# Filler matmuls in TensorE's early waits, and ternary weights made from two signs

## What was changed

A GpSimd memset fills a [128, 512] bf16 tile with ones. `fill(bank, n)` issues n matmuls of 128 by 128 weights against 512 columns of that tile into a PSUM bank whose contents nobody reads. It is called after the first embed, after the two early rounds, and in the first two attention steps.

The ternary weights were made on VectorE in two instructions each, a comparison with the negative threshold and a comparison with the positive one less the first. Now ScalarE writes sign(w - t) and sign(w + t) as bf16 into tiles that are free by then, and VectorE joins them by min(max(sign(w - t), 0), sign(w + t)). The VectorE order at the end changes: the reduction `sum_dots` and `norm_mid(1)` come ahead of the ternary instructions, and `weigh` of the last tile ahead of `ternary_2`.

```diff
+            def fill(bank, n):
+                for _ in range(n):
+                    nc.tensor.matmul(bank, filler[:, 0:P], filler[:], start=True, stop=True)
...
             pe.wait_ge(ones_set, 3)
+            pe.wait_ge(filler_set, 1)
             embed(0, range(C))
+            fill(ps_w[:, 0, :], 12)
             for r in range(EARLY):
                 count(r)
                 embed(1, range(3 * r, 3 * r + 3))
                 total(r)
+                fill(ps_w[:, 0, :], 3)
...
                 if 0 in rr:
                     total(rr[0])
+                if s == 0:
+                    fill(ps_o[:, :], 10)
                 if 1 <= s < TILES - 1:
                     project(s + 1, range(1 if s == 1 else 2, 5))
+                if s == 1:
+                    fill(ps_o[:, :], 10)
...
                 spread(s, range(0, at))
+                if s < 2:
+                    fill(ps_o[:, :], 4)
                 if 2 in rr:
                     count(rr[2])
...
+            def signs_w1(half):
+                if half == 0:
+                    act.wait_ge(ffn_in, 16 * N_FFN)
+                    act.wait_ge(select_step, 13)
+                cols = hid_half(half)
+                for i, edge in enumerate((below, above)):
+                    nc.scalar.activation(w1signs[:, i, :, cols], w1t_sb[:, :, cols], ACT.Sign, bias=edge(0, HALF))\
+                        .then_inc(w_signed, 1)
+
+            def signs_w2():
+                for i, edge in enumerate((below, above)):
+                    nc.scalar.activation(w2signs[:, i], w2f_sb[:], ACT.Sign, bias=edge(1)).then_inc(w_signed, 1)
...
             take_yT(0)
+            signs_w1(0)
+            signs_w1(1)
+            signs_w2()
             spread_beta()
...
+            nc.gpsimd.memset(filler[:], 1.0).then_inc(filler_set, 1)
...
             def ternary_1(half):
-                dve.wait_ge(tern_step, 2 * half + 1)
+                dve.wait_ge(w_signed, 2 * (half + 1))
                 cols = hid_half(half)
-                nc.vector.scalar_tensor_tensor(w1q[0:HALF, :, cols], w1t_sb[:, :, cols], above(0, HALF),
-                                               w1neg[:, :, cols], ALU.is_gt, ALU.subtract).then_inc(tern_step, 1)
+                nc.vector.scalar_tensor_tensor(w1q[0:HALF, :, cols], w1signs[:, 0, :, cols], 0.0, w1signs[:, 1, :, cols],
+                                               ALU.max, ALU.min).then_inc(tern_step, 1)
...
             aggr_mid(s - 1)
-            negatives_1(0)
-            ternary_1(0)
-            negatives_1(1)
-            ternary_1(1)
             sum_dots(s)
             norm_mid(1)
+            ternary_1(0)
             invert_att(s)
+            ternary_1(1)
+            weigh(s + 1)
             ternary_2()
-            weigh(s + 1)
             split_y(1)
```

More of the change, by code:

```diff
@@ L107, in vit_block @@
         ones_bf = sb("ones_bf", [P, P], BF16)
+        filler = sb("filler", [P, 512], BF16)
         twos_bf = sb("twos_bf", [P, 2, 2], BF16)
@@ L155, in vit_block @@
         w1t_sb = sb("w1t_sb", [HALF, 2, HID])
-        w1neg = sb("w1neg", [HALF, 2, HID], BF16)
         gb1_s = sb("gb1_s", [HALF, 2, 2])
@@ L160, in vit_block @@
         hi_value = w2_work[:, :, :].rearrange("p i n -> p (i n)")
-        w2q, w2neg = (w2_work[:, i, :].rearrange("p (c n) -> p c n", n=D) for i in range(2))
+        w2q = w2_work[:, 0, :].rearrange("p (c n) -> p c n", n=D)
         w2g = sb("w2g", [P, C, D + 1])
@@ L185, in vit_block @@
         asum = sb("asum", [P, 2])
+        w1signs = wide[0:HALF, :].bitcast(BF16)[:, 0:4 * HID]\
+            .rearrange("p (i k n) -> p i k n", i=2, k=2)
+        w2signs = cmask[:, :].rearrange("p (i c n) -> p i c n", i=2, n=D)
         part = sb("part", [P, 3], F16)
@@ L225, in vit_block @@
         ones_set = sem("ones_set")
+        filler_set = sem("filler_set")
         tok_done = sem("tok_done")
@@ L301, in vit_block @@
         next_all = sem("next_all")
+        w_signed = sem("w_signed")
         tern_step = sem("tern_step")
@@ L334, in width, with above, below @@
             return P + BATCH if t == CLS_WITH else P
+        def above(m, n=P):
+            return sel[0:n, 10, m:m + 1]
+        def below(m, n=P):
+            return sel[0:n, 11, m:m + 1]
         def hid_half(i):
@@ L524, in beta_row @@
             def beta_row():
-                pe.wait_ge(tern_step, 6)
+                pe.wait_ge(tern_step, 3)
                 pe.wait_ge(bet_ready, 1)
@@ L573, in hidden @@
                     pe.wait_ge(b1_in_w1q, 48)
-                    pe.wait_ge(tern_step, 2)
+                    pe.wait_ge(tern_step, 1)
                     pe.wait_ge(w_copied, TILES)
@@ L581, in hidden @@
                     if t == 0 and c == C // 2:
-                        pe.wait_ge(tern_step, 4)
+                        pe.wait_ge(tern_step, 2)
                     for k in range(2):
@@ L821, in gelu @@
                 nc.scalar.activation(glsq[:, t % 2, :, 0:n], gl[:, t % 2, :, 0:n], ACT.Square).then_inc(glsq_ready, 1)
+            def signs_w1(half):
[9 more added lines that the diff above has]
+                    nc.scalar.activation(w2signs[:, i], w2f_sb[:], ACT.Sign, bias=edge(1)).then_inc(w_signed, 1)
             def gamma_w2():
                 act.wait_ge(gb_ready, 2)
-                act.wait_ge(tern_step, 6)
+                act.wait_ge(tern_step, 3)
                 for c in range(C):
@@ L1348, in negative_threshold, with ternary_1, ternary_2 @@
                 nc.vector.tensor_scalar(sel[:, 11, :], sel[:, 10, :], -1.0, None, ALU.mult).then_inc(select_step, 1)
[L1350 to L1360, removed]
-                cols = hid_half(half)
-                nc.vector.tensor_scalar(w1neg[:, :, cols], w1t_sb[:, :, cols], below(0, HALF), None, ALU.is_lt)\
-                    .then_inc(tern_step, 1)
-            def ternary_1(half):
-                dve.wait_ge(tern_step, 2 * half + 1)
-                cols = hid_half(half)
-                nc.vector.scalar_tensor_tensor(w1q[0:HALF, :, cols], w1t_sb[:, :, cols], above(0, HALF),
-                                               w1neg[:, :, cols], ALU.is_gt, ALU.subtract).then_inc(tern_step, 1)
[L1371 to L1375, removed]
+            def ternary_1(half):
+                dve.wait_ge(w_signed, 2 * (half + 1))
+                cols = hid_half(half)
+                nc.vector.scalar_tensor_tensor(w1q[0:HALF, :, cols], w1signs[:, 0, :, cols], 0.0, w1signs[:, 1, :, cols],
+                                               ALU.max, ALU.min).then_inc(tern_step, 1)
+            def ternary_2():
+                dve.wait_ge(w_signed, 6)
+                nc.vector.scalar_tensor_tensor(w2q, w2signs[:, 0], 0.0, w2signs[:, 1], ALU.max, ALU.min)\
+                    .then_inc(tern_step, 1)
             def scale_gb():
```

## What the kernel has to compute

```python
h = layernorm(x); w = (h @ w_qkv) per head            # 12 heads of 64, 65 tokens
Pi = softmax(sum(normed(w)**2) * temp); dots = sum(Pi_norm * w*w)
out = -(w * Pi) / (1 + dots); h = h + out @ w_out + b_out

def _sparse_ternary_linear(x, W, b, sparsity):
    absW = jnp.abs(W)
    scale = jnp.mean(absW)
    thresh = jnp.quantile(absW, sparsity)             # sparsity 0.5
    q = jnp.sign(W) * (absW > thresh).astype(W.dtype)
    return jnp.einsum('bnd,hd->bnh', x, q * scale) + b
# twice: 192 -> 768, gelu, layernorm, 768 -> 192
```

## Baseline

| | before |
|---|---|
| median of 2 runs (lowest, highest) | 196.69 us (195.51, 197.88) |
| the profiled execution, its span | 196.83 us, 194.7 us |
| busy PE, DVE, ACT, POOL | 157.1, 140.4, 96.4, 72.1 us |
| chain that ended last: PE, DVE, issue | 51%, 22%, 8% |
| granted clock 0 to 50 us | 1.00 |
| granted clock 50 to 55, 55 to 65, 65 to 70 us | 0.76, 0.50, 0.87 |
| granted clock 70 to 75, 75 to 80, 80 to 85 us | 0.81, 0.50, 0.67 |
| granted clock 85 to 120 us | 1.00 |
| granted clock 135 to 140, 140 to 145 us | 0.80, 0.52 |
| one ScalarE sign instruction over 896 columns (L728) | 1.04 us |
| GpSimd busy 130 to 135 us | 3.78 us |

### Its profile

One profiled execution on the slowest core, in us unless ns is written; L12 is line 12 of the kernel. 1 busy time (PEld: TensorE's weight loads), 2 busy tenths in 40 slices (PEclk: granted clock), 3 DMA queues, 4 the chain that ended last, 5 costly groups with the idle time before them and its releaser, 6 DMA issues.

```text
span 194.7 us, 4350 instructions
## 1 busy us (share of the span) xinstructions
PE 157.1 (81%) x1615; PEld 143.4 (74%) x1615; DVE 140.4 (72%) x392; ACT 96.4 (49%) x239; POOL 72.1 (37%) x153
## 2 busy tenths in 40 slices
PE   0807999977478869999999988466599899999980
PEld 0706999976368858988888878455499699997980
DVE  2334455567787995688989899989983688888651
ACT  1008575655765285749695642150845045672320
POOL 0002154476940012042424146316815173444752
PEclk9999999999955695599999999789669999999997
DMA  5799990000000000000000000000000001001001
GB/s 198 199 306 330 394 273 0 5 0 0 3 1 0 3 2 2 3 0 0 3 3 0 5 2 0 3 0 0 0 0 3 0 0 24 22 24 30 16 20 40
DMA packets 4406, 9.32 MB, mean 48 GB/s; under 512 B 1089, under 2 KB 2401, under 8 KB 4258
## 3 DMA queue, kind: packets, MB, share of 16 engines
q1 hardware_dynamic: 3586, 7.22, 11.9%
q10 hardware_dynamic: 800, 1.84, 3.2%
HBM read 8.25 MB, written 0.80 MB: 46 GB/s over the span
## 4 chain that ended last, share of the span: by engine, by line
PE 51%; DVE 22%; issue 8%; POOL 7%; DMA 6%; ACT 4%; ACTq 0%; POOLq 0%; DVEq 0%
PE ps_o L510 8%; DMA flat<-in_w_t 6%; PE ps_b L586 5%; PE ps_t L604 4%; PE ps_o L604 4%; PE ps_b L495 4%; PE ps_w L462 3%; PE ps_w L586 3%; PE ps_b L433 3%; DVE cmask L1110 3%; DVE ds L1250 2%; PE ps_c L408 2%; PE ps_l L433 2%; DVE wp L1237 2%; ACT signs L728 2%
## 5 line engine op out<-in xcount | busy, mean ns | idle before, releaser
L462 PE MATMUL ps_w<-hT_all,wqkv_sb 96*128 96x128 f32 (+1 forms) x192 | 31.5, 317 | 0.0
L462 PEld LDWEIGHTS ps_w<-hT_all,wqkv_sb 96*128 96x128 f32 x192 | 27.5, 220 | 0.7 <-issue 0.2
L510 PE MATMUL ps_o<-wout_sb,oT 128*128 128x192 f32 x96 | 23.5, 390 | 2.2 <-POOL oT L952 2.2
L408 PEld LDWEIGHTS ps_c<-twos_bf,cmask 128*128 128x128 bf16 x359 | 13.3, 99 | 15.7 <-DVE cmask L1110 13.9
L408 PE MATMUL ps_c<-twos_bf,cmask 128*128 128x2 bf16 x359 | 13.9, 165 | 12.5 <-DVE cmask L1110 11.3
L510 PEld LDWEIGHTS ps_o<-wout_sb,oT 128*128 128x128 f32 x96 | 19.0, 228 | 2.6 <-POOL oT L952 2.4
L495 PE MATMUL ps_b<-pi,ri_sb 128*128 128x132 f32 x96 | 17.6, 327 | 1.7 <-DVE pi L1226 1.7
L728 ACT ACTIVATE signs<-lo,cand 128x896 bf16<-128x896 uint16 x16 | 16.6, 1038 | 3.3 <-DVE cand L1118 2.8
L728 ACT ACTIVATE signs<-hi,cand 128x896 bf16<-128x896 uint16 x15 | 15.6, 1041 | 5.1 <-DVE cand L1118 4.8
L939 POOL TENSOR_TENSOR att<-ds,inv_sum 128x12 f32<-128x12 f32 x8 | 1.8, 223 | 41.6 <-DVE ds L1250 41.6
L1118 DVE SCALAR_TENSOR_TENSOR cand<-ps_c,qs,base 128x1 f32<-128x1 f32 x31 | 6.6, 214 | 14.6 <-PE ps_c L418 14.1
(11 more groups left out here) (192 smaller groups left out, 398.3 us busy)
## 6 DMA issues: line engine op xcount, KB each, us to landing
x_sb<-in_x_t SPq DMA_DIRECT2D x8, 384.0 KB, 15.0
out<-fin SPq DMA_DIRECT2D x16, 48.0 KB, 1.9
tokw_sb<-in_tok_w ACTq DMA_DIRECT2D x1, 576.0 KB, 4.7
flat<-in_w_flat SPq DMA_DIRECT2D x1, 576.0 KB, 10.3
flat<-in_w_t ACTq DMA_DIRECT2D x1, 576.0 KB, 11.0
wqkv_sb<-in_w_qkv SPq DMA_DIRECT2D x1, 576.0 KB, 15.6
wout_sb<-in_w_out SPq DMA_DIRECT2D x1, 576.0 KB, 18.3
w1t_sb<-in_w_t SPq DMA_DIRECT2D x1, 576.0 KB, 17.6
```

The costliest lines, as they stand in the source:

```text
L408: last = nc.tensor.matmul(cnt_part, cmask[:, k * P:(k + 1) * P], twos_bf[:, int(both), :], start=(k == 0), stop=(k == chunks - 1))
L462: last = nc.tensor.matmul(ps_w[:, c // 3, (c % 3) * n:(c % 3 + 1) * n], wqkv_sb[:, k, c * P:(c + 1) * P], hT_all[:, k, at:at + n], start=( ...
L510: last = nc.tensor.matmul(ps_o[:, 0:D], oT[:, t % 2, c, :], wout_sb[:, c, :], start=(c == 0), stop=(c == C - 1))
```

## Measured

The edit saved 3.3% of the run time.

| | before | after |
|---|---|---|
| median (lowest to highest, runs) | 198.97 us (195.51 to 200.13, 10) | 194.15 us (188.85 to 196.49, 11) |
| ratio, 95% interval | | 0.967, 0.9515 to 0.9825 |
| profiled execution, its span | 196.83 us, 194.7 us | 196.49 us, 194.3 us |
| busy PE, DVE, ACT, POOL | 157.1, 140.4, 96.4, 72.1 us | 165.3, 135.1, 101.3, 72.3 us |

The kernel is faster: 4.8 us between the medians; whether by more than 2% the interval leaves open. Runs of one kernel spread over up to 4% (188.85 to 196.49 us), the ratio compares only those runs of each kernel that lie near its fastest and so is not the quotient of the medians, and the profiled run of after is its slowest while that of before lies 2 us under its median. The two spans differ by 0.4 us, so in these two traces gains and losses nearly cancel, and they show where each of them sits.

What follows compares the result with a forecast made beforehand. It took TensorE's lower clock between about 52 and 84 us, and at the end a reduction held back by VectorE's ternary instructions, as binding. 196.7 - 2.4 - 2.5 - 1.0 + 0.6 gave about 191.4; predicted 191.5 us, range 187.0 to 196.0.

Steps and rivals of the forecast that it cites:

- The mis-sized term: At the end, the reduction starts near 131.5 instead of 135.20 us, with GpSimd busy until about 135: 1.0 us gained.
- the first fall: Clock drop after TensorE's 2.36 us mask wait: ten fillers prevent it, matmuls between 53 and 60 us give back 2.4 us.
- The third tile's pass: Search and attention for the third tile, 16.13 us against 9.60 for the following: about 5 us possible, half counted, 2.5.
- The doubt stated beside that term: No filler lies in the thin stretch, 68 to 73 us, just ahead of the third tile's clock fall; so half counted.
- The early fillers: Three fillers after the second early total, where TensorE is itself the chain, cost 0.6 us.

## Review

### Why the prediction was right or wrong

The forecast of 191.5 us (187 to 196) was right in direction, and 194.15 us lies in its range, but its terms were wrong nearly one by one, and their errors cancelled.

**The main cause.** The larger part of the gain comes from the ternary rewrite with its new VectorE order. Without any filler it took 194.6 us against 199.42 for the kernel before on the same chip; the whole change took 194.15 against 198.97. The stretch from the last instruction of the search's threshold to the second group of hidden matmuls took 9.0 to 10.1 us in the seven traces with both halves of the rewrite (9.0 without fillers, 10.1 in the whole change) and 12.0 to 12.3 us in the four others. Both halves are needed: the new order alone, and the two signs alone, left that stretch at 12 us and took 198.28 and 198.88 us against 199.14. The order lets VectorE do the attention reduction at once; the signs on ScalarE (3.4 us for four passes) keep the weights from coming later for it.

Among the fillers, those of the embedding helped (with the rewrite 193.16 us beside the 194.6 without any), and those of the attention steps did not: on one chip the whole change took 194.16 us and the rewrite with the embedding's fillers alone 192.35.

How the gain divides is less sure than its direction. The traces show 1.9 to 3.3 us of it in that stretch, not all of the 4.8, since no usual run of the kernel before was traced. The ratios to the kernel before, taken near the lowest times of each kernel, are 0.991 (0.983 to 0.999) for the rewrite alone and 0.967 for the whole change, as if the fillers brought more. But the rewrite with the embedding's fillers got 0.986 beside the 0.991 and 0.964 on another chip, with a lowest time of the kernel before of 194.88 us on the first and 197.46 on the second. Ratios from two chips can therefore not be set against each other so finely; on the one chip the rewrite is the larger part of what it and the embedding's fillers bring together.

**The mis-sized term.** The prediction said that the end would gain 1.0 us, because GpSimd is busy with its split until about 135 us and the second ternary half comes later. GpSimd did hold the product back in the whole change, and the second half did come later, 5.1 us after the threshold instead of 3.9; the reciprocal that stands ahead of its join in VectorE's program waited 1.18 us for GpSimd. From the threshold to the end the whole change's trace was still 2.6 us shorter than before's, and with the rewrite alone 3.7. What was left out is that TensorE's combine and hidden matmuls just behind also ran at the lower clock level: twelve combine matmuls took 4.21 us before, 2.70 in the whole change and 2.13 with the rewrite alone. That part is not the rewrite's alone, because the fall comes and goes between runs: the rewrite with the embedding's fillers took 2.64 us for them in one trace and 2.13 in another.

**"I expect the first fall to go": wrong.** In the trace of after the clock had a mean of 0.59 between 46 and 50 us and so fell before the ten fillers of the first step; they ran at the lower level and held the next count back about 2 us. The first attention step, from the eleventh total of the search to the fifteenth, took 11.1 us instead of 12.2, a gain of 1.1 where 2.4 was counted. With the fillers alone they came in time and the clock held until 58 us, and that step took 10.3 us; then it fell all the same, and ten fillers of the second step took 3.68 us on the chain. The prediction sized fillers by the upper level alone.

**The second step's fillers, a cost put at nothing: wrong.** The sum has no term for the ten and four fillers of the second attention step. That step took 10.5 us in the whole change instead of 7.2, and 7.8 in the kernel without its fillers.

**The third tile's pass, counted at 2.5 us: wrong.** It took 15.69 us against 16.13 before. In every trace taken the clock was low again for some 10 us, beginning 0.5 to 3.5 us ahead of its start. The doubt stated beside that term, that no filler lies in the thin stretch just ahead, was the better forecast.

**The early fillers, counted as a loss of 0.6 us: wrong in sign.** The profile of before shows a granted clock of 1.00 there, but its embed matmuls tell otherwise: 0.36 us each (2.13 us for six) against 0.18 us later (1.41 us for eight). With the early fillers the eleventh total of the search came at 48.1 to 49.4 us, without them at 49.5 to 52.1. Added to the rewrite, they took the median from 194.6 to 193.16 us on one chip; a second comparison on another chip gave 192.35.

**The base.** The sum started from 196.7 us, the median of two runs. More runs of the kernel before gave 198.97 to 199.51. The forecast difference of 5.2 us and the measured one of 4.8 are close, by cancelling errors. In the two traces the start, up to the eleventh total, gained 0.5 us, the first step 1.1, the third tile's pass 0.4 and the end 2.6; the second step lost 3.3, and 0.8 more went between that pass and the threshold, which stays open.

That one kernel's time differs so much between runs goes, as far as the traces show, with where the clock falls. The Trainium skill, in "TensorE: Matmul & The Clock Gate", section "What's actually happening", says that the window of the clock's monitor runs freely and is not reset when a kernel starts, so that the point of transition differs from run to run. The traces agree: of two executions of the same kernel (the rewrite with the embedding's fillers, on two chips) one had no fall on record before 48.9 us and its eleventh total at 48.1 us, the other fell at 15.9 and rose at 19.3, and had it at 49.4.

### What to carry to other kernels

A filler matmul is cheap only while the clock is up (here ten took 2.32 us at the upper level, and nine 3.5 to 4.0 us where it was down): where it stands in program order ahead of real work, size it at the lower level, and put it only into a wait that is longer than that. When work moves to another engine, move the order with it: here each alone did next to nothing, and together they made two engines work side by side. Check the granted clock against the duration of a known matmul, and take the base time from more than two runs when the clock moves within a kernel. Trace a usual run and not only a quick one before dividing a gain among its causes.

### What the runs showed of the hardware

The granted clock can stay low while TensorE has no pause that the profile shows. The stretch of the third tile's pass in after (busy time of PE, PEld, DVE, ACT, POOL with counts, clock, DMA share, GB/s):

```profile
74.00:84.00 10.00, 9.98 (x77) 9.54 (x76) 5.97 (x21) 6.28 (x20) 1.82 (x3) 0.50 0.01 2
```

TensorE is busy for 9.98 of 10 us and stays at 1.2 GHz; in before too it stayed there from 73.1 to 83.3 us.

The profile reads 1.00 for a stretch of which it has no record: in before, the embed matmuls up to 21 us take twice their later time at a stated clock of 1.00.

VectorE's second ternary half took twice the first where GpSimd's product ran beside it (kernel with the new order alone, VectorE, then GpSimd):

```profile
133.19 1.01 DVE L1368 SCALAR_TENSOR_TENSOR w1q<-w1t_sb,sel,w1neg 96x768 bf16<-96x768 f32 x1
...
135.84 2.11 DVE L1368 SCALAR_TENSOR_TENSOR w1q<-w1t_sb,sel,w1neg 96x768 bf16<-96x768 f32 x1
```

```profile
135.43 1.71 POOL L952 TENSOR_TENSOR oT<-wp,att 128x768 f32<-128x768 f32 x1 [0.34 <-DVE att L1257]
```

The Trainium skill, in "SBUF — State Buffer", section "Who interferes with whom", says that a VectorE instruction with two SBUF inputs contends with a GpSimd instruction that reads SBUF. The trace agrees, with 2.11 us against 1.01. Beside the first half GpSimd ran too, but only an instruction on 128x1 elements that was issued 0.1 us later; there it was GpSimd's that took longer, 1.32 us against 0.55 for the same one after the product. This is a part of what the new order alone pays, since it moves the second half next to that product.
